# Graph kernel: pair blocks copied into strip order in DRAM during the second attention pass

### What is the reference?

```python
for i in range(3):
    h = x @ Ws[i]
    agg = segment_sum(h[src] * enorm, dst)            # sum over targets
    x_ = relu(agg + self_norm * h + bs[i])
    diff2 = (x_[src] - x_[dst]) ** 2
    gg = tanh(segment_sum(diff2, src) / out_cnt)      # sum over sources
    x = (1.0 - gg) * x + gg * x_
```

### What does the change do?

During the second attention pass the SyncE queue now also copies the blocks from `pairs` into two new DRAM tables, `by_target` and `by_source`, 25 copies of 800 KB each: two before the loop over groups, and four in each of its twelve turns. The convolutions read their strips from these tables, 6,400 bytes per partition in one piece. The extra blocks (`load_extras`) are still read from `pairs`.

```diff
-def load_key_rows(sp, loc, rowb, loaded, used):
+def load_key_rows(sp, C, loc, rowb, loaded, used):
...
+    strips = ((C.by_target, target_strips(C)), (C.by_source, source_strips(C)))
+
+    def lay_out(o, j):
+        to, frm = strips[o]
+        sp.dma_start(to[bass.ds(j, 1)], frm[bass.ds(j, 1)]).then_inc(C.laid_out, 16)
+
     for u in range(U):
         issue(0, u)
+    for o in range(2):
+        lay_out(o, NT - 1)
     with sp.Fori(1, NG // U) as i:
         for u in range(U):
             sp.wait_ge(used, nth(i - 1, u))
             issue(i, u)
+            if u % 2:
+                lay_out(u // 4, (i - 1) * 2 + u // 2 % 2)
+    sp.wait_ge(C.laid_out, 16 * 2 * NT)
...
-        by_target, by_source = target_strips(C), source_strips(C)
+        by_target, by_source = C.by_target, C.by_source
...
-        by_source = source_strips(C)
+        by_source = C.by_source
...
-            by_target = target_strips(C)
+            by_target = C.by_target
...
+        C.by_target = nc.dram_tensor("by_target", [NT, P, NT, P], F16).ap()
+        C.by_source = nc.dram_tensor("by_source", [NT, P, NT, P], F16).ap()
...
+            C.laid_out = top.sem("laid_out")
```

More of the change, by code:

```diff
@@ L1365, in _ @@
             def _(sp):
-                load_key_rows(sp, C.loc32, rowb, rows_loaded, oht_ready)
+                load_key_rows(sp, C, C.loc32, rowb, rows_loaded, oht_ready)
         def in_turn(eng, step):
```

### Where does the old version spend its time?

How to read it: one execution, slowest core, us unless ns; L and a number is a source line. 1 busy time by engine, 2 the same in 40 slices (tenths; PEclk the granted TensorE clock), 3 DMA queues, 4 the chain that set the end, 5 groups by cost and what they waited for, 6 DMA issues and landing times. The chain is left out here.

```text
span 5171.1 us, 76773 instructions
## 1 busy us (share of the span) xinstructions
PE 3127.4 (60%) x19683; PEld 2366.0 (46%) x19684; DVE 3333.1 (64%) x10456; ACT 1289.7 (25%) x3822; POOL 3233.7 (63%) x4033
## 2 busy tenths in 40 slices
PE   4552327776885266661676676678588788624443
PEld 1221226554774155551533533535577777523333
DVE  7875468776996577775464464465788788654443
ACT  2663016661110011110000000000266566400000
POOL 4887778987876277763176177174177677137774
PEclk7876659985555555555877877879899899855555
DMA  9000026767775244443967978965166567112222
GB/s 364 18 3 3 20 64 196 203 196 216 226 222 138 59 100 102 102 77 71 182 164 171 176 164 178 169 160 129 36 167 169 142 172 168 54 34 52 53 53 45
DMA packets 925260, 648.54 MB, mean 125 GB/s; under 512 B 588787, under 2 KB 820861, under 8 KB 921213
## 3 DMA queue, kind: packets, MB, share of 16 engines
q1 hardware_dynamic: 808460, 394.26, 31.0%
q0 software_dynamic: 116464, 250.40, 19.3%
HBM read 439.15 MB, written 205.20 MB: 125 GB/s over the span
## 5 line engine op out<-in xcount | busy, mean ns | idle before, releaser
L524 POOL DMA_INDIRECT records<-graph_r,graph_addr x391 | 500.9, 1281 | 193.5 <-issue 175.1
L1157 POOL DMA_INDIRECT fild_g<-table,fild_ring x416 | 395.9, 952 | 266.9 <-ACT fild_ring L1171 140.5
L1157 POOL DMA_INDIRECT gatBp_g<-table_head,gatBp_ring x416 | 412.8, 992 | 231.9 <-issue 125.9
L1221 PE MATMUL fild_ps<-fild_g,fild_oh 128*128 128x128 f32 x832 | 213.2, 438 | 351.6 <-DMA fild_g<-table,fild_ring 222.3
L1132 ACT CAST pairs_blk<-pairs_p_b 128x512 f16<-128x512 f32 x512 | 284.7, 587 | 343.8 <-PE pairs_p_b L1112 236.4
L1110 PE MATMUL pairs_p_b<-pairs_blk,pairs_oh 128*128 128x256 f16 x1024 | 274.9, 296 | 144.6 <-ACT pairs_blk L1132 126.9
L1221 PEld LDWEIGHTS fild_ps<-fild_g,fild_oh 128*128 128x128 f32 x832 | 185.2, 327 | 379.5 <-DVE fild_oh L1272 212.9
L163 POOL DMA_INDIRECT gatAp_held_heads_late<-table_heads,gatA_head_index x272 | 291.2, 1070 | 96.9 <-issue 82.2
L1087 DVE TENSOR_TENSOR pairs_oh<-iota,graph_keys 128x1536 bf16<-128x1536 bf16 x256 | 240.8, 956 | 137.4 <-PE pairs_p_b L1112 130.3
L1284 DVE TENSOR_TENSOR fil_agg<-fil_agg,fild_ps 128x128 f32 x416 | 119.6, 287 | 293.7 <-PE fild_ps L1221 248.4
L438 ACT ACTIVATE sort_prod<-sort_ohp,h_now 128x128 f16<-128x128 f16 x816 | 241.4, 387 | 178.5 <-DVE sort_ohp L412 178.5
(11 more groups left out here) (850 smaller groups left out, 9447.8 us busy)
## 6 DMA issues: line engine op xcount, KB each, us to landing
gcnw_strip<-pairs SPq DMA_DIRECT2D x150, 800.0 KB, 7.7
pairs<-gatA_skip SPq DMA_DIRECT2D x27, 1600.0 KB, 40.4
pairs<-pairs_blk SPq DMA_DIRECT2D x640, 64.0 KB
gatAp_g<-head_rows SPq DMA_DIRECT2D x104, 272.0 KB, 2.9
gatAp_rowb<-loc SPq DMA_DIRECT2D x104, 256.0 KB, 3.8
gatBp_rowb<-loc SPq DMA_DIRECT2D x104, 256.0 KB, 3.4
attD_g<-attrD SPq DMA_DIRECT2D x104, 256.0 KB, 4.2
attS_g<-attrS SPq DMA_DIRECT2D x104, 256.0 KB, 4.3
```

Of the source, the lines that this page charges most:

```text
L524: self.nc.gpsimd.indirect_dma_start(self.records, bass.IndirectOffsetOnAxis(ap=self.addr[:, c:c + 1], axis=0), self.r[:, c, :], None, boun ...
L1157: pool.indirect_dma_start(rows(u, k), None, table, bass.IndirectOffsetOnAxis(ap=ring[:, u, k:k + 1], axis=0)).then_inc(gathered[u], 16)
L1221: last = nc.tensor.matmul(at(k), oh[:, k, :], rows[:, k, :], start=True, stop=True)
```

### How fast was the old version?

| what | us or share |
|---|---|
| median of three runs | 5169.03 (5159.72 to 5176.06) |
| the profiled execution, its own time | 5172.74 |
| its span in the trace | 5171.1 |
| TensorE matmul / VectorE / GpSimd busy | 60% / 64% / 63% |
| mean granted TensorE clock | 0.714 |
| second attention pass, loop over edges | about 1760 to 2300 us from the span's start |
| target passes, matmuls on strips | 2479 to 2579, 2871 to 2971, 3264 to 3363 us |
| source passes, matmuls on strips | 2638 to 2775, 3030 to 3165, 3423 to 3560 us |

### Did it help?

The kernel now needs 1.2% less time.

The kernel with the change takes 5108.56 us (median of 4 runs, 5101.72 to 5109.78), against 5166.32 us before (4 runs, 5159.72 to 5176.06). The ratio is 0.9884, with a 95% interval of 0.9865 to 0.9903, so 50 to 70 us are saved. The profiled execution took 5101.72 us, with a span of 5100.1 us.

A forecast was written before the change was run, and what follows sets the result against it. It took strip loads to bound the target passes, TensorE the source passes and GpSimd's gather issue the second attention pass. The sum was 5169 less 72 plus 25, about 5122 us, range 5082 to 5175.

The forecast's parts named there:

- The gain: Three target passes: with rows of 6,400 bytes TensorE sets the pace, and nearly all of 72 us of strip waits go.
- TensorE's need: Target passes: TensorE needs a strip of 800 KB every 2.9 us, some 285 GB/s, against 3.8 us at 216 GB/s.
- The source passes: Source passes: nothing gained, since TensorE is busy there for 138.00 of 138.00 us.
- The cost of the copies: Second attention pass: 416 gathers lengthen from 992 to 1,043 ns, 21 us added, 25 us allowed with queueing of key rows.
- the allowance: The 25 us added to the forecast for slower gathers and key rows queueing behind copies in the second attention pass.
- That the copies fit into the idle time of the DMA engines in the second attention pass: 50 copies, 190 to 300 us of all DMA engines, should fit a pass about 540 us long at DMA share 0.43.
- The way to end slower: Second attention pass 20% longer, costing about 108 us; kernel about 5205 us. Chance of ending slower overall: 0.13.

### Why the prediction came out right in direction and range, and which term was wrong

**The main cause.** Before the change, TensorE waited in the three target passes for strips that arrived as 256-byte pieces at about 216 GB/s. Read in pieces of 6,400 bytes, they arrive at 302 GB/s, and TensorE sets the pace. The three passes fell from 298.0 us to 229.6, by 68.4 us, while the median of the kernel fell from 5166.3 us to 5108.6, by 58 us (50 to 70); the two profiled executions, from which the passes are read, differ by 71.0 us. With target strips alone copied, the kernel took 5099.6 us, so all of the gain is there. With strips that lie together in DRAM but are read in 256-byte pieces, it took 5165.0 us and a target pass 99.7 us, so the size of the pieces is what counts. The Trainium skill, "DMA: Bandwidth & Descriptors", section "Specifications", asks for at least 512 bytes a transfer for the full rate; the 216 GB/s and 302 GB/s on the two sides of that size agree, though the higher one is what TensorE asked for and not the limit of the engines (DMA share 0.90, the time that packets took over the time of 16 engines).

**The gain, forecast at nearly all of 72 us of waits: right in size (68.4 us), in part by luck, as two misses offset each other.** Of 71.3 us of listed waits, 12.2 us remained, one wait in each pass at the fourth strip, behind extra blocks that are still read in small pieces. About 9 us came on top that the list of waits didn't show. An estimate accounts for it: a matmul is drawn 273 ns long in the trace, but they follow one another at 108 ns, so up to 165 ns of every wait lies hidden under the matmul before it, and 59 of the 62 waits went away. The prediction took TensorE's need as 2.9 us a strip; 25 matmuls at 108 ns are 2.7 us.

**The source passes, forecast to gain nothing: right.** They take 137 us whether their strips come in small pieces or in large ones (a DMA share of 0.99 or 0.70), with TensorE busy throughout.

**The cost of the copies, forecast at 25 us: the step that failed.** The prediction took the 1,043 ns of a gather in the source pass for the effect of the DMA load there, and charged the 51 ns of difference to each of the 416 gathers of the attention pass. The runs show no such effect. In the source pass a gather still takes 1,039 ns now that the DMA share has dropped from 0.99 to 0.70, and in the attention pass it takes 992, 999 and 989 ns at shares of 0.43, 0.75 and 1.05. The two passes gather from different tables; what makes their gathers differ by 50 ns stays open. With all 50 copies made and none used, the kernel took 5169.8 us against 5167.6 us, a ratio of 1.0008 (0.9998 to 1.0018): about 4 us by the ratio, and not clear of zero. With the allowance the forecast was 5122 us, 13 us above the measured time; without it the same sum gives 5097 us, 12 us below, so the nearness of the forecast does not tell the two apart, and the run with unused copies does.

**That the copies fit into the idle time of the DMA engines in the second attention pass: right.** They raised the DMA share from 0.43 to 0.75. By the row of the queue that carried them, which rose from 17.1% to 53.2% of the 16 engines over 510 us, 152,759 packets more took 184 us of all engines; for all 160,000 pieces that makes an estimate of 193 us, at the low end of the 190 to 300 us forecast. The pass is set by GpSimd's issue of gathers, and went from 536.8 us to 537.8.

**The way to end slower, copies twice as slow as strip loads, saturated DMA engines, and gathers and key rows waiting behind copies: not reached, and real as to the key rows.** A piece of a copy took about 19 ns of one engine's time, and one of a strip load 24 ns, so the copies were not slower. With every copy made twice the DMA share rose to 1.05, the pass grew by 41 us, and the wait was for key rows, which share the copies' queue; the gathers, which have another queue, were waited for less than before. The Trainium skill, "DMA: Bandwidth & Descriptors", section "Queues, rings and completion order", says that each DMA engine takes its queues in turn. No run here shows the turns themselves; what fits them is that GpSimd still issued 78 gathers in 100 us while key rows landed after 9.3 us instead of 4.1. VectorE's wait for gathers fell from 107 us to 31, but VectorE also came to them later, held up by key rows for 113 us.

### What carries over to other kernels?

Data that is read several times in small pieces by a stage that waits for it can be rearranged once by DMA in a stage that another engine bounds; here 25 of the 50 copies earned everything, and the copies for a stage bound by TensorE earned nothing. Before charging a cost to contention, look for the same instruction at another load in the same trace: a difference between two stages is not an effect of load until one of them has been seen at both. Ask also how far the room reaches, and what else stands in the same queue.

### What did the runs show of the hardware?

DRAM-to-DRAM copies in 256-byte pieces were no slower than loads of such pieces into SBUF. During the copies their queue took 184 us more of 16 engines for 152,759 packets more, about 19 ns of one engine's time for each (an estimate that takes the key rows in that queue as unchanged; with every copy made twice it gives 20 ns). The strip loads of the kernel before took 124.9% of 16 engines over 50 us for 42,420 packets, or 24 ns each. GpSimd's issue of a gather did not depend on the load of the DMA engines: 992, 999 and 989 ns at shares of 0.43, 0.75 and 1.05.
